# Strips issued from two queues, mixture products rearranged, first outputs stored in halves

### Which function is being tuned?

```python
x = conv(sx, w_down, stride=2, groups=256)          # 3x3, two input channels each: (8, 256, 64, 64)
labels = kmeans(minmax(x[0]))                       # 256 channels of image 0, 8 clusters, 10 iterations
v5 = cluster_means(x, labels)                       # (8, 8, 64*64)
mu, var = gmm_fit(v5)                               # 2 components, 10 iterations over 4096 pixels
y = sigmoid(einsum(order(mu, var), w_conv))
up = repeat(y[:, labels] * x + x, 2, axis=1) * w_up
x = bilinear_up_x2(up) + sx                         # (8, 512, 128, 128)
y = mean(x, axis=(2, 3))
y = relu6(batchnorm(w_fuse @ relu6(w_guide @ y)))
return x + y[:, :, None, None]
```

### What was edited?

- The first input channel of every strip is still issued by SyncE, the second one by ScalarE: the first six at its start, and the others after the sums of a pair of strips are copied out of PSUM.
- The small constants `kst` trade places with `xp`, so that slots 1 and 2 overlap only what the clustering is through with; slots 0, 1 and 2 are loaded before the wait for the last strip's sums, slots 1 and 2 after `km_done`.
- The product of ones and zeros that opened the odds' sum in PSUM is gone; the first product of coefficients opens it.
- The product that makes the own mean stands between the last two cluster means, and 8 instead of 10 keep-clock products follow.
- Outputs 0, 1 and 2 get their shift and are stored in halves (upper rows of both channels, then lower rows); before, only the first channel of output 0 was. VectorE's order in output 0 follows this. The copies of the next pairs, which stood between the two shifts of an output, stand behind all four halves for these three.

```diff
@@ -51,7 +51,7 @@
 
 
 WARM = 7, 7
-WARM_START = 10, 3, 1
+WARM_START = 8, 3, 1
 WARM_LAST = 7, 7
 WARM_GATES = 5, 3, 6
 
@@ -112,6 +112,7 @@
 SCRATCH = 64
 
 STORES_FIRST = 14
+HALVED = 3
 
 SUMMED_FROM = [S - (SUMMED - t + TILES - 1) // TILES for t in range(TILES)]
 
@@ -185,13 +186,14 @@
         xin = early(XBUF * XIN).rearrange("p (b i r w) -> p b i r w", b=XBUF, i=2, w=W)
         acc = early(ACCS * 2 * CN).rearrange("p (a i n) -> p a i n", a=ACCS, i=2)
         taps = early(2 * TILES * len(ALL_TAPS) * G).rearrange("p (k n g) -> p k n g", k=2 * TILES, g=G)
+        kst = early(K_ALL)
         xp = early(2 * TILES * CN).rearrange("p (a t n) -> p a t n", a=2, t=TILES)
+        CLUSTERED_SLOT = above[0] // SLOT
         xT = early(2 * TILES * P).rearrange("p (h c) -> p h c", h=2)
         gram = early(TILES * TILES * P).rearrange("p (t c) -> p t c", t=TILES)
         cov = early(TILES * TILES * P).rearrange("p (t c) -> p t c", t=TILES)
         gdiag = early(P)
         spread = early(3 * TILES * P).rearrange("p (v t c) -> p v t c", v=3, t=TILES)
-        kst = early(K_ALL)
         gsum = early(TILES * TILES * P).rearrange("p (a c) -> p a c", a=TILES)
         dots, dist, kt, point_sq, member_n = (early(TILES * K).rearrange("p (t k) -> p t k", k=K) for _ in range(5))
         klt, keq = (early(K * K).rearrange("p (k m) -> p k m", k=K) for _ in range(2))
...
@@ -444,7 +446,7 @@
 
         def store_dmas(o, i):
 
-            return slot_dmas(o, i) + (slot(o, i) == 0)
+            return slot_dmas(o, i) + (slot(o, i) < 2 * HALVED)
 
         def up_ready(eng, o, h):
 
@@ -467,31 +469,29 @@
 
         block = ctx.enter_context(nc.Block())
 
+        def load_strip(eng, g, i):
+
+            im, s, t = place(g)
+            if g >= XBUF:
+                eng.wait_ge(conv_ps, g - XBUF + 1)
+                eng.wait_ge(halo, g - XBUF + 1)
+                if g - XBUF >= STEPS:
+                    eng.wait_ge(sums_done, g - XBUF - STEPS + 1)
+            eng.dma_start(xin[:, g % XBUF, i, 1:XR + 1, :].rearrange("c r w -> c (r w)"),
+                          strips[im][t, :, i, s, :]).then_inc(x_in[g % XBUF], 16)
+
         @block.sync
         def _(sp):
-            def load_strip(g, parts=range(2)):
-                im, s, t = place(g)
-                if g >= XBUF:
-
-                    sp.wait_ge(conv_ps, g - XBUF + 1)
-                    sp.wait_ge(halo, g - XBUF + 1)
-                    if g - XBUF >= STEPS:
-                        sp.wait_ge(sums_done, g - XBUF - STEPS + 1)
-                for i in parts:
-                    sp.dma_start(xin[:, g % XBUF, i, 1:XR + 1, :].rearrange("c r w -> c (r w)"),
-                                 strips[im][t, :, i, s, :]).then_inc(x_in[g % XBUF], 16)
-
             for g in range(XBUF):
-                load_strip(g, range(1))
+                load_strip(sp, g, 0)
                 if g == 0:
                     sp.dma_start(kst[:, K_WD:K_ALL], consts[:, C_WD:C_SIGNED]).then_inc(tables_in, 16)
-                load_strip(g, range(1, 2))
                 if g == 1:
                     sp.dma_start(kst[:, 0:K_WD], consts[:, C_SEED:C_WD]).then_inc(ident_in, 16)
                     sp.dma_start(cst_first[:, 0:C_SEED], consts[:, 0:C_SEED]).then_inc(ident_in, 16)
             sp.dma_start(cst_last[:, L_SIGNED:L_A0], consts[:, C_SIGNED:C_A0]).then_inc(setup_in, 16)
             for g in range(XBUF, BOTH):
-                load_strip(g)
+                load_strip(sp, g, 0)
             sp.dma_start(cst_last[:, L_A0:], consts[:, C_A0:]).then_inc(over_strips_in, 16)
             for tile, src in ((wg[:, :, :], w_guide), (wgx[:, :, :], w_guide_x), (wf[:, :, :], w_fuse)):
                 sp.dma_start(tile, src).then_inc(weights_in, 16)
@@ -502,16 +502,20 @@
                     sp.dma_start(residual(o, i)[:, at:at + n],
                                  xv[t, :, i, src:src + n]).then_inc(xres_in[slot(o, i)], 16)
 
+            def store_half(o, h, i):
+                s, t = out_place(o)
+                (at, dst, n), *others = pieces(o)
+                upper = (at, dst, CR * W),
+                lower = (at + CR * W, dst + CR * W, n - CR * W), *others
+                sp.wait_ge(half_result, 4 * o + 2 * h + i + 1)
+                for at, dst, n in (upper, lower)[h]:
+                    sp.dma_start(ov[t, :, i, dst:dst + n],
+                                 residual(o, i)[:, at:at + n]).then_inc(stored[slot(o, i)], 16)
+
             def store(o, i):
                 s, t = out_place(o)
                 parts = pieces(o)
-                if slot(o, i) == 0 and o == 0:
-                    (at, dst, n), *others = parts
-                    sp.wait_ge(first_half, 1)
-                    sp.dma_start(ov[t, :, i, dst:dst + CR * W],
-                                 residual(o, i)[:, at:at + CR * W]).then_inc(stored[slot(o, i)], 16)
-                    parts = (at + CR * W, dst + CR * W, n - CR * W), *others
-                sp.wait_ge(result[i], o + 1)
+                sp.wait_ge(result[i], o + 1 - HALVED)
                 for at, dst, n in parts:
                     sp.dma_start(ov[t, :, i, dst:dst + n],
                                  residual(o, i)[:, at:at + n]).then_inc(stored[slot(o, i)], 16)
@@ -520,8 +524,9 @@
             for r in range(SLOTS):
                 if r == EARLY_SLOT:
 
+                    sp.wait_ge(km_done, 1)
+                if r == CLUSTERED_SLOT:
                     sp.wait_ge(sums_done, STEPS)
-                    sp.wait_ge(km_done, 1)
                     sp.wait_ge(conv_ps, BOTH)
                 if r == SLOTS - 2:
                     sp.wait_ge(up_ps[1], 1)
@@ -529,7 +534,11 @@
 
                     sp.wait_ge(excite_ps, 1)
                 load_residual(*outputs[r])
-            for q in range(2 * STEPS):
+            for o in range(HALVED):
+                for h in range(2):
+                    for i in range(2):
+                        store_half(o, h, i)
+            for q in range(2 * HALVED, 2 * STEPS):
                 store(*outputs[q])
 
                 if q == STORES_FIRST - 1:
...
@@ -595,6 +603,8 @@
 
         @block.scalar
         def _(act):
+            for g in range(XBUF):
+                load_strip(act, g, 1)
             act.wait_ge(tables_in, 16)
             diagonals(act, 1)
 
@@ -673,6 +683,8 @@
                 if k > 0:
                     take_ref(2 * k - 2)
                     take_ref(2 * k - 1)
+                    for g in range(2 * k - 2, 2 * k):
+                        load_strip(act, g + XBUF, 1)
                 if k < PAIRS:
                     multiply(2 * k + 1)
                 if k > 0:
@@ -694,6 +706,8 @@
                 sum_inputs(g + 1)
                 take_own(g)
                 take_own(g + 1)
+                for n in range(g + XBUF, min(g + XBUF + 2, BOTH)):
+                    load_strip(act, n, 1)
                 multiply(g + 3)
 
             def take_half(o, i):
@@ -721,14 +735,12 @@
                 act.activation(c, c, ACT.Identity, bias=shift[:, 2 * t + i:2 * t + i + 1])
                 act.drain().then_inc(result[i], 1)
 
-            def add_first_shift():
-
-                for h in range(2):
-                    if h == 1:
-                        act.wait_ge(up_added, 1)
-                    c = residual(0, 0)[:, h * CR * W:(h + 1) * CR * W]
-                    act.activation(c, c, ACT.Identity, bias=shift[:, 2 * out_place(0)[1]:2 * out_place(0)[1] + 1])
-                    act.drain().then_inc(first_half if h == 0 else result[0], 1)
+            def add_shift_half(o, h, i):
+                s, t = out_place(o)
+                act.wait_ge(up_taken[h] if i == 1 else (up_half_added, up_added)[h], o + 1)
+                c = residual(o, i)[:, h * CR * W:(h + 1) * CR * W]
+                act.activation(c, c, ACT.Identity, bias=shift[:, 2 * t + i:2 * t + i + 1])
+                act.drain().then_inc(half_result, 1)
 
             for e in range(EM_ITERS):
                 act.wait_ge(em_var, e + 1)
@@ -751,10 +763,12 @@
             act.activation(gate_exp[:, :], logit[:, :], ACT.Exp, scale=-1.0).then_inc(gate_exp_ready, 1)
             take_pairs(1)
             act.wait_ge(params, 1)
-            add_first_shift()
-            add_shift(0, 1)
-            take_pairs(2)
-            for o in range(1, STEPS):
+            for o in range(HALVED):
+                for h in range(2):
+                    for i in range(2):
+                        add_shift_half(o, h, i)
+                take_pairs(o + 2)
+            for o in range(HALVED, STEPS):
                 for i in range(2):
                     add_shift(o, i)
                     take_half(o + 2, i)
...
@@ -864,6 +878,8 @@
                     m = by_halves(ps[:, PS_SMALL, SM_MEAN:SM_MEAN + 1], mean_all[:, t, :], own_sum[:, t:t + 1],
                                     start=t == 0, stop=t == TILES - 1)
                 m.then_inc(mean_ps, 1)
+
+            def mixture_rows():
```

(20 more changed lines are left out.)

### Where does the old version spend its time?

The page is one execution under the profiler, slowest core; times in us unless marked ns, Lnnn a source line. Parts: engine busy times, 40 slices in busy tenths (PEclk is TensorE's granted clock), DMA queues, the critical chain, the costliest instruction groups (busy, mean ns, idle before and its releaser), DMA issues.

```text
span 423.8 us, 9706 instructions; the slowest of 8 cores (416.3 to 423.8 us)
## 1 busy us (share of the span) xinstructions
PE 314.0 (74%) x3876; PEld 189.8 (45%) x3876; DVE 242.3 (57%) x742; ACT 226.5 (53%) x349; POOL 78.4 (18%) x101
## 2 busy tenths in 40 slices
PE   0249988889788899999899999998999986800000
PEld 0014544444344344433238888786777774600000
DVE  1534776556545566654756666369999986830000
ACT  2442545454327976786415666316999998740000
POOL 1000000000230000001000000004877776500000
PEclk9988999999999899999999999699999999965555
DMA  7999999999999999999949999968899999999997
GB/s 211 323 332 343 339 336 333 348 315 317 341 343 343 336 334 314 339 323 342 332 154 290 337 340 344 343 228 290 324 349 315 287 309 313 356 370 352 352 356 289
DMA packets 20924, 136.07 MB, mean 321 GB/s; under 512 B 2704, under 2 KB 3984, under 8 KB 5520
## 3 DMA queue, kind: packets, MB, share of 16 engines
q1 hardware_dynamic: 20880, 135.46, 94.9%
HBM read 101.90 MB, written 33.55 MB: 320 GB/s over the span
## 4 chain that ended last, share of the span: by engine, by line
PE 54%; DMA 16%; issue 5%; DVE 5%; ACT 3%; SPq 3%; ACTq 2%; DVEq 0%
PE ps L811 22%; DMA slots<-x_own 13%; PE ps L856 8%; PE ps L846 8%; PE ps L930 6%; PE ps L1083 5%; DMA slots<-x_ref 3%; ACTq L722 2%; SPq L502 2%; PE ps L923 2%; PE ps L804 2%; ACT pairs L711 2%; ACT slots L721 1%; DVE slots L1527 1%; DVE slots L1181 1%
## 5 line engine op out<-in xcount | busy, mean ns | idle before, releaser
L811 PE MATMUL ps<-slots 64*32 64x512 f32 (+1 forms) x1792 | 116.3, 640 | 34.1 <-DMA slots<-x_ref 18.2
L1181 DVE SCALAR_TENSOR_TENSOR slots<-slots 128x512 f32<-128x512 f32 x88 | 60.3, 751 | 53.6 <-ACT slots L612 53.6
L571 POOL TENSOR_TENSOR interp<-cst_first 128x512 f32<-128x512 f32 x60 | 61.1, 1040 | 112.8 <-PE ps L1083 112.8
L1527 DVE SCALAR_TENSOR_TENSOR slots<-ps,scale,slots 128x1024 f32<-128x1024 f32 (+1 forms) x61 | 73.5, 1261 | 10.0 <-DMA slots<-x_own 7.4
L811 PEld LDWEIGHTS ps<-slots 64*32 64x32 f32 x1792 | 33.6, 108 | 85.1 <-issue 84.7
L1083 PE MATMUL ps<-interp,pairs 128*128 128x256 f32 x240 | 60.1, 393 | 11.1 <-DVE slots L1527 6.6
L721 ACT ACTIVATE slots<-slots,shift 128x2048 f32<-128x2048 f32 x29 | 57.9, 1997 | 6.2 <-DVE slots L1527 6.0
L1083 PEld LDWEIGHTS ps<-interp,pairs 128*128 128x128 f32 x240 | 42.2, 189 | 23.7 <-issue 9.5
L563 POOL COPY slots<-slots 128x256 f32<-128x256 f32 x28 | 11.9, 423 | 177.6 <-DMA slots<-x_ref 87.4
L612 ACT ACTIVATE slots<-slots 128x512 f32<-128x512 f32 x40 | 28.9, 776 | 22.2 <-DMA slots<-x_ref 16.2
L622 ACT ACTIVATE slots<-slots 128x2048 f32<-128x2048 f32 (+2 forms) x24 | 39.1, 1629 | 2.4 <-issue 0.4
(11 more groups left out here) (189 smaller groups left out, 303.7 us busy)
## 6 DMA issues: line engine op xcount, KB each, us to landing
slots<-x_own SPq DMA_DIRECT2D x58, 1024.0 KB, 21.0
slots<-x_ref SPq DMA_DIRECT2D x32, 1024.0 KB, 23.3
out<-slots SPq DMA_DIRECT2D x26, 1024.0 KB, 32.1
slots<-x_own SPq DMA_DIRECT2D x4, 960.0 KB, 10.1
out<-slots SPq DMA_DIRECT2D x3, 960.0 KB, 4.0
first_slot<-x_own SPq DMA_DIRECT2D x1, 1024.0 KB, 6.4
late_slot<-x_own SPq DMA_DIRECT2D x1, 1024.0 KB, 6.2
out<-first_slot SPq DMA_DIRECT2D x1, 1024.0 KB, 32.5
```

Of the source, the lines that this page charges most:

```text
L571: return pool.tensor_tensor(rows, cst_first[:, at:at + count].unsqueeze(2).to_broadcast([P, count, W]), cst_first[:, C_U:C_U + W].unsqueez ...
L811: mm = pe.matmul(dst[:, :, 1:] if kx == 0 else dst, taps[rows_, 2 * t + i, tap, :], tap_input(g, i, ky, kx)[rows_], start=n == 0, stop=last)
L1181: dve.scalar_tensor_tensor(so_far, tap_input(g, i, ky, kx), wd[:, 2 * t + i, k:k + 1], so_far, ALU.mult, ALU.add).then_inc(tap_done, 1)
L1527: m = dve.scalar_tensor_tensor(dst, up[:, at], scale[:, 2 * t + i:2 * t + i + 1], dst, ALU.mult, ALU.add)
```

### How long did it take before?

| | |
|---|---|
| time, median of 2 runs | 425.31 us (424.93 to 425.69) |
| the profiled execution's own time | 426.36 us |
| its span on the slowest core | 423.8 us (cores: 416.3 to 423.8 us) |
| PE, DVE, ACT, POOL busy | 314.0, 242.3, 226.5, 78.4 us |
| moved | 136.07 MB, mean 321 GB/s |
| strips of image 0, own strips: first and last issue | 0.7 to 80.5 us, 91.1 to 191.4 us |
| first residual issued, last own strip's sums done | 194.3 us, 216.4 us |
| mixture iterations | 222.3 to 282.3 us |
| first store issued | 288.68 us |

### What happened to the run time?

Run time stayed within half a per cent, down by 0.49%.

The changed kernel takes 423.17 us (median of 20 runs, 421.39 to 424.56), the kernel before beside it 425.21 us (19 runs, 423.17 to 427.12): a ratio of 0.9951, 95% interval 0.9935 to 0.9966, which is 2.1 us of the 425.2. By the 2% bound it is the same; it is faster by a little. Ratios and their intervals are worked out from undisturbed executions alone (in others the cores of one die run at a lower clock and take some per cent longer), so that a ratio need not be the quotient of the two medians beside it.

What follows compares the result with a forecast made beforehand. Transfers bind wherever strips, residuals or outputs move; last strip, mixture steps and first stores set the end. Gains of 1.2 + 0.4 + 0.5 + 0.5 less 0.5 make 2.1 us, so 423.2 us, range 419.5 to 427.0.

Steps and rivals of the forecast that it cites:

- The zeros' product: Mixture iterations: it holds TensorE when the coefficients are ready, ten times at 0.11 to 0.17 us; removal gains about 1.2 us.
- The own mean's product: Before the mixture iterations: its 0.40 us product moves from behind the last cluster means to between them, gaining 0.4 us.
- Strips issued from two engines: Strip loads: issuing from two engines saves perhaps 0.5 us at the start; ScalarE's later last loads lose 0.5 us.
- The strongest rival: Strip loads: last second channels arrive behind SyncE's three residual loads, 3 MB or 9.3 us, giving 432 us; no separate chance.
- Two residual slots loaded early: After the clustering: loads fill the first idle DMA stretch, but only lengthen the second before the first store; counted as nothing.
- The first outputs stored in halves: Output stage: stores come sooner where the DMA share is 0.59 of 3 us; at most 1.2 us, counted 0.5 us.

Runs made afterwards that it cites:

- the mixture part alone: Kernel before without the zeros' product, own mean between the last two cluster means, 8 keep-clock products for 10: 424.01 us beside 426.10, ratio 0.9944.

### Why was the prediction right in its number, and where its steps missed?

The forecast was 423.2 us (419.5 to 427.0), most likely within 2%; measured were 423.17 us. The sum was 2.1 us of gain, and so is the result, but that they agree is luck: a loss at the start and a gain from stops and clock falls, neither of which stood in the sum, made up for each other in part.

The main cause of the measured gain is that the product on zeros, which opened each mixture iteration's sum in PSUM, is gone: its own time, and with it 64 instructions of TensorE's stream. With the product out, the own mean's product moved and two keep-clock products fewer, and nothing else changed, the kernel's time is 0.9944 of before (0.9918 to 0.9970), with the product out alone 0.9970 (0.9951 to 0.9990); all of the change gives 0.9951.

- **The zeros' product, forecast at 1.2 us (0.11 to 0.17 us in each of ten iterations).** It is 0.9 us: an undisturbed iteration got 0.11 us shorter, but the first of them by nothing and the fourth by 0.02 us. The sum had no term for the rest. On seven of eight cores before, TensorE was held up in the eighth iteration, in the middle of 32 matmuls with nothing to wait for: by 0.07 to 0.33 us on four of them, and on three by 0.4 to 0.8 us, and then its clock fell to half. These three needed 52.4 to 53.8 us from the first to the tenth iteration, 2.2 to 3.5 us more than the mean of the others (50.3); after the change every core needed 49.3. They were the slowest cores of the profiled launch, and the slowest core is the metric. Over eight cores the iterations shortened by 2.1 us, of which 0.8 are the product's. The hold-up ends with the arrival of a block of instructions: where TensorE stood idle, its products went on 1.0 to 1.5 us behind the arrival of a 16 KB packet of the instruction queue. Of 48 profiled cores whose stream had 64 more instructions ahead of that place, 27 showed TensorE idle there (0.2 to 1.35 us), 17 a shorter delay, and 4 none; the clock fell near 267 us on 11 of the 27 and on none of the other 21. On 24 cores of kernels without those instructions there was neither delay nor fall. With the product out but as many instructions put back, by splitting keep-clock products, all eight cores were held up again (six with idle time), and the kernel took 1.0008 of the time before (0.9987 to 1.0030): of the gain nothing was left that can be measured. What makes the clock fall after one stop and not after another stays open.
- **The own mean's product, forecast at 0.4 us for its move from behind the last cluster means to between them.** From the last strip's sums to the first iteration 4.77 us before, 4.50 with the product moved: 0.27 us. VectorE's next large step reads the cluster means too; after the change it waits 0.63 us more for them, as the trace of the slowest core shows.
- **Strips issued from two engines, forecast at nothing (0.5 us gained at the start, 0.5 lost by late issues).** This step failed. With this part alone the kernel took 1.0027 of the time (0.9997 to 1.0057), and the last own strip's sums came 0.9 us later, as in the full change (217.9 and 217.8 us; 216.7 to 217.5 in the seven kernels whose loads SyncE alone issues). At the start nothing is saved: the small tap constants, issued second by SyncE, landed after 13.4 us instead of 6.6 (means of eight cores), and ScalarE's first product moved from 12.0 to 18.9 us. Until the constants landed, SyncE's queue had moved 1.3 MB and ScalarE's 2.2 MB of strips; before, it was 1.5 MB in one queue (cores 0 and 6). The Trainium skill, DMA: Bandwidth & Descriptors, Queues, rings and completion order, says that SyncE and ScalarE each own a row of rings and that every DMA engine serves the rows in turn, a packet at a time. By that rule strips of ScalarE's go between the constants' packets and those ahead of them, and the trace agrees, with the 2.2 MB. The first own strip's sums are 1.2 us late already, so the loss dates from the first image; whether from that start or from transfers that are a little slower with two queues (332.6 GB/s against 333.9 from 20 to 190 us, mean of eight cores; 333.6 to 334.6 in the kernels with one) was not told apart.
- **The strongest rival, at 432 us: the last second channels arrive behind three residuals loaded early.** It did not happen: the last own sums come at 217.83 us with the residuals loaded early, and at 217.87 us with ScalarE issuing but no early residuals.
- **Two residual slots loaded early, forecast at nothing, since all residuals that have room are in before the first store anyway.** Right, and for that reason: alone they gave 1.0010 (0.9985 to 1.0036). The DMA engines were busy from 213 to 218 us and idle from 284 to 287 us.
- **The first outputs stored in halves, forecast at 0.5 us of 1.2 to be had.** Alone 0.9973 (0.9946 to 1.0001); from the first store to the end 0.5 us less. The size agrees with the forecast, but neither the time nor the profiles settle it: the kernels whose output stage is that of before took 134.6 to 136.1 us for this stage, and the whole change 134.8 as before did. The kernel with the mixture part alone took 135.3, with stores that begin 1.1 us earlier.

In short: 1.2 + 0.4 + 0.5 us were forecast; found were 0.9 and 0.3, and for the halves nothing that can be told from the spread. A start that was to be neutral cost 0.9 us, and 1.3 us on the mean core, more on the slowest, came from hold-ups and clock falls that were gone. That makes 1.6 us, and the mean core's span in the two profiles fell from 420.4 to 418.8 us; the median time of the slowest core, over some 20 executions of each kernel, fell by 2.1.

### What carries over to other kernels?

Look at every core of a launch, stage by stage: a mean or one core hides a fault that strikes some cores only, and it is the slowest core that is timed. Where TensorE stops with nothing to wait for, at the same instruction on several cores, suspect its instruction stream. Fewer instructions ahead of that place were the remedy here, and fillers that keep the clock should be few and wide, not many and narrow. When a second engine starts to issue transfers, put the small ones that the first work needs ahead of both engines' large ones; this advice follows from the delay at the start and was not tried.

### What did the runs show of the hardware that was not expected?

- TensorE's instructions arrive in blocks by a queue of the DMA engines. The profile lists it as a queue of its own; 0.49 MB in 30 packets are 16 KB each:

```profile
q8 instruction: 30, 0.49, 0.6%
```

(this line is of the kernel with the product out and the stream as long as before; before it reads 30, 0.49, 0.4%). That this queue is TensorE's is inferred: over the whole trace a packet starts every 260 or so of TensorE's recorded matmuls and weight loads. The Trainium skill, Runtime: NRT & Kernel Launch, Instruction fetch mechanics, says that the sequencer fetches blocks of 16 KB, 256 instructions, by a DMA queue of its own, and that the cost is mostly hidden. The size agrees with the packets; at the place of the stop the cost was hidden on 4 of the 48 cores, a delay of up to 0.3 us on 17, and idle time of up to 1.35 us on 27.
- That other transfers make the block late is not shown. The packets took 0.9 to 2.1 us near 265 us, with the DMA engines busy nearly all the time; but over all traces they took 0.88 to 1.76 us (median 0.98) where the engines were all but idle, and 0.96 us at the median where they were busy 80% of the time or more.
- A stop of 0.24 us was followed by a fall of the clock on one core (core 5 before: 53.8 us for the iterations), and one of 1.10 us was not on another (core 1 of the kernel with the stream as long as before: 50.8 us). With a fall the iterations were 2.0 to 5.8 us longer than on cores of the same kernel without idle time.
- Two more keep-clock products in a group, at equal columns, cost little by themselves: 49.5 us against 49.3 over nine iterations, with the delay in the eighth taken off. What they cost was the hold-up, 0.2 to 1.3 us on every core.
